# Cross-attention with stacked rows: a stack's rows lie four partitions apart, one copy per half of the head slots

## The chip, the cores and the metric

The kernel runs on one core of one Trainium2 chip. A time is that of one execution on the device in microseconds (us). Before the change it is 339.33 us, the median of 3 runs (333.78 to 339.42).

## What is computed

Eight batches of 256 rows with 256 features go through a gated cross-attention with 16 heads of 16 features, and then through a gated coupling network of three cycles. All of it is float32. Cut to what matters here:

```python
x = x + tanh(g_xattn[0]) * xattn(layernorm(x), ctx, ctx, Wq, bq, Wk, bk, Wv, bv, Wo, bo)
x = x + tanh(g_ffn[0])   * ffn(layernorm(x), ...)          # three cycles, not touched

def xattn(query, key, value, ...):                          # per head, d_k = 16
    q, k, v = proj(query, Wq, bq), proj(key, Wk, bk), proj(value, Wv, bv)
    scores = einsum('bhqd,bhkd->bhqk', q, k) / sqrt(16.0)
    p_attn = softmax(scores, axis=-1)
    return einsum('bhqk,bhkd->bhqd', p_attn, v).reshape(B, S, 256) @ Wo.T + bo
```

## The kernel before

**Scores from stacks.** q and k are each split into a high and a low part in a short float format (q_hi, q_lo, k_hi, k_lo), so that three products of parts give a score at nearly full precision. A head has only 16 features, so the three products are one matmul over stacked rows: q_st holds [q_hi, q_lo, q_hi] and k_st holds [k_hi, k_hi, k_lo], 48 rows in all. Two heads share a tile of 128 partitions: one at partitions 0 to 47, the other at 64 to 111. A tile has 8 slots of such pairs (`j`, 0 to 7), 256 columns each, and there is a ring of three q_st and three k_st tiles (`RING`).

Each score is computed twice. `max_product` (line 578) multiplies the 48 rows, and VectorE takes each row's negative maximum from PSUM. The maxima are split into two parts, transposed on TensorE, copied to max_t by ScalarE, and written by DMA into rows 48 and 49 of each half of q_st (`store_max`, line 334); in k_st these rows are ones. `exp_product` (line 585) then multiplies 50 rows, transposed, so the maximum is already subtracted, and ScalarE takes the exponential. The product with the values follows (`times_values`).

**The stack copies.** The projections leave q_hi, q_lo, k_hi and k_lo in SBUF as [128 partitions, 2 halves of features, 256 columns]. SP copies them from SBUF to SBUF (`stack_part`, lines 304 to 309): for each of the six stacked blocks and each half `c`, one DMA of 128 KB that reads 128 partitions and writes 16 neighbouring partitions with all 8 slots. That is twelve copies per batch. TensorE waits for all twelve at slot 0 (line 606).

**The order of the work.** The kernel is a pipeline written out by hand. `run_steps` goes through steps 1 to 9; in step s batch s is projected and stacked (stage A), batch s-1 has its maxima taken (B), batch s-2 its exponentials (C), batch s-3 its output projection (D), and batch s-4 its transposed state (E). Batches 0 and 1 are projected and stacked ahead of step 1. Each engine runs its own list of instructions in order and waits on semaphores. In a step every engine goes through the slots j = 0 to 7. On TensorE (line 784) a slot is the scores of batches B and C, the value product, and one piece of the other stages: at j 0 and 1 transposes of the context and of x, at j 2 the q projection, at j 3 the k projection, at j 4 the transposed maxima of the first half and the output projection, at j 5 and 6 the value projection. SP's step (line 369) is: the max copies of C's second half, the loads of x and context two batches on, the q copies, the k_hi copies, the max copies of B's first half, the k_lo copies. TensorE starts step s+1 when the stacks of batch s are in, and its first exponentials when the first half's max copies are in.

The stages after the attention (from step 8 on, with the coupling network to the end) use the same engines; the change doesn't touch them, except that the buffers of q_hi to k_lo are used again there after the last stack copies (`split_hi`, line 911).

At the start VectorE fills k_st[0] with ones and GpSimd k_st[1] (line 400) and, behind the first rstd (`zero_rest`, line 406), k_st[2]. The rows of W_q and W_k, and their biases, are loaded in the order (parity of the head, feature, pair of heads), lines 346 and 903.

Of the kernel before, what the change touches and what calls it, by code (L numbers as in the profile page):

```python
# [17 lines left out]
FP32 = mybir.dt.float32  # L18
# [5 lines left out]
P = 128  # L24
B, S, D = 8, 256, 256
H = 16
DK = D // H
# [6 lines left out]
MAX_ROW = 3 * DK  # L34
RING = 3
STACKED = 16 * 6 * C
# [56 lines left out]
def build(nc, x, ctx_in, g_xattn, g_ffn, wq, bq, wk, bk, wv, bv, wo, bo,  # L93
          w1, b1, w2, b2, w3, b3, w4, b4, gw1, gb1, gw2, gb2, gw3, gb3, arange, out):
    with ExitStack() as stack:
# [20 lines left out]
        ones = sb("ones", [P, P])  # L116
        half_neg = sb("half_neg", [P, TC])
# [44 lines left out]
        max_parts = sb("max_parts", [P, 2, C, 2, HC // 2, TC], F32R)  # L162
# [71 lines left out]
        stacked = [sem(f"stacked{u}") for u in range(RING)]  # L234
        max_stored = [sem(f"max_stored{half}") for half in range(2)]
        weight_in = [sem(f"weight_in{i}") for i in range(4)]
        k_ones = [sem(f"k_ones{u}") for u in range(RING)]
        stored = sem("stored")
# [55 lines left out]
        def _(sp):  # L294
# [26 lines left out]
            def stack_keys_hi(at):  # L321
# [4 lines left out]
                stack_part(at, k_st, 0, k_hi)  # L326
                stack_part(at, k_st, 1, k_hi)

            def stack_keys_lo(at):

                sp.wait_ge(k_lo_done, at.count(2, 2))
                stack_part(at, k_st, 2, k_lo)

            def store_max(at, half):

                sp.wait_ge(max_t_copied, at.count(2, half + 1))
                for c in range(C):
                    first = c * GROUP_ROWS + MAX_ROW
                    sp.dma_start(q_st[at.ring][first:first + 2, half * (HC // 2):(half + 1) * (HC // 2), :].bitcast(FP32),  # L339
                                 max_t[half][c * HC * TC:(c + 1) * HC * TC, :].bitcast(FP32)).then_inc(max_stored[half], 16)  # L340
# [3 lines left out]
            for i, bias in enumerate((bq, bk)):  # L344
                for c in range(C):
                    sp.dma_start(bqk[:, i, c:c + 1], bias.rearrange("(h c r a) -> c r h a", c=C, r=DK, a=1)[c],
# [1111 lines left out]
```

## Time and profile before

| | |
|---|---|
| median of 3 runs | 339.33 us (333.78 to 339.42) |
| the profiled execution | 339.76 us |
| its span in the trace | 337.6 us |
| mean granted TensorE clock | 0.87 |
| TensorE busy (matmul) | 266.9 us, 79% |
| VectorE busy | 193.5 us, 57% |
| ScalarE busy | 171.1 us, 51% |
| GpSimd busy | 110.4 us, 33% |
| DMA, SP's queue | 20.26 MB, its packets took 39.5% of 16 engines' span |

The span runs from the first instruction to the last; the execution's time has 2.2 us around it. PE is TensorE, DVE VectorE, ACT ScalarE, POOL GpSimd, SP SyncE; PEq, SPq and so on are the engines' queues. Shares are means over the whole span, which has three parts here: a startup to 31 us, the attention steps to 232 us, and the coupling network. What a part is limited by is read from waits and windows of that part.

### The profile page before, as it was taken

What the parts mean: (1) busy time and instruction counts of PE and PEld (TensorE: products, weight loads), DVE (VectorE), ACT (ScalarE), POOL (GpSimd) and SP (SyncE); (2) the same over time, 40 slices, a digit from 0 to 9 for tenths busy, and PEclk for the clock granted to TensorE, in tenths of its full rate; (3) what the DMA queues carried; (4) which work ended last, traced back from release to release, by engine and by line L of the source; (5) the groups of instructions that cost most, each with busy time, mean ns of one, the idle gap of its engine ahead of it and who ended that gap; (6) DMA issues with size and microseconds to landing.
All of it is one profiled execution on the core that took longest, in us unless ns stands there. A gap on an engine that the chain in (4) does not pass through costs nothing.

```text
span 337.6 us, 5571 instructions
## 1 busy us (share of the span) xinstructions
PE 266.9 (79%) x1916; PEld 179.5 (53%) x1916; DVE 193.5 (57%) x477; ACT 171.1 (51%) x364; POOL 110.4 (33%) x151
## 2 busy tenths in 40 slices
PE   2861369929967978986995995997997898999970
PEld 1651256616745755754663673674655585566530
DVE  6451757944874864773773674746112032988746
ACT  2340005615644654663564564647566644566683
POOL 7100430910331332323314005006509159990000
PEclk9995557976997995996997898999897997999995
DMA  7199971891590690591193095000000000000015
GB/s 188 62 135 160 124 168 64 104 88 38 98 121 4 130 122 4 116 122 16 34 123 38 2 132 59 4 4 1 2 2 0 2 0 0 0 3 0 3 62 187
DMA packets 24571, 21.28 MB, mean 63 GB/s; under 512 B 3776, under 2 KB 24512, under 8 KB 24544
## 3 DMA queue, kind: packets, MB, share of 16 engines
q1 hardware_dynamic: 23440, 20.26, 39.5%
q10 hardware_dynamic: 576, 0.52, 0.6%
q8 instruction: 16, 0.26, 0.4%
q0 software_dynamic: 528, 0.14, 0.3%
q14 instruction: 11, 0.09, 0.1%
HBM read 5.97 MB, written 2.10 MB: 24 GB/s over the span
## 4 chain that ended last, share of the span: by engine, by line
PE 50%; DMA 17%; SPq 17%; DVE 6%; ACT 5%; issue 4%; DVEq 1%; POOL 0%; ACTq 0%
SPq L308 14%; DMA k_st<-k_lo 14%; PE bank L684 8%; PE bank L713 7%; PE bank L551 7%; PE bank L581 6%; PE bank L641 6%; PE bank L545 5%; PE bank L704 3%; PE bank L662 3%; SPq L339 3%; PE bank L589 2%; DMA q_st<-max_t 2%; PE bank L722 2%; DVE neg_max L1197 1%
## 5 line engine op out<-in xcount | busy, mean ns | idle before, releaser
L1197 DVE TENSOR_REDUCE neg_max<-bank 128x2 f32<-128x512 f32 x128 | 82.3, 685 | 63.9 <-PE bank L581 63.9
L1020 ACT ACTIVATE probs<-bank 128x512 f32<-128x512 f32 x128 | 69.6, 599 | 48.6 <-PE bank L589 48.6
L581 PE MATMUL bank<-k_st,q_st 48*128 48x256 f32 x256 | 53.8, 355 | 43.1 <-DMA k_st<-k_lo 33.4
L581 PEld LDWEIGHTS bank<-k_st,q_st 48*128 48x128 f32 x256 | 39.0, 225 | 60.0 <-DMA k_st<-k_lo 36.5
L589 PE MATMUL bank<-q_st,k_st 50*128 50x256 f32 x256 | 51.1, 335 | 2.1 <-ACT probs L1020 2.1
L641 PE MATMUL bank<-probs,v_sl 128*32 128x256 f32 x512 | 45.8, 433 | 0.6 <-ACT probs L1020 0.6
L589 PEld LDWEIGHTS bank<-q_st,k_st 50*128 50x128 f32 x256 | 36.9, 210 | 5.6 <-issue 3.0
L441 POOL TENSOR_TENSOR var_eps<-mean_var_all,eps 128x2 f32<-128x2 f32 x8 | 1.6, 195 | 97.0 <-DVE mean_var_all L1238 97.0
L441 POOL TENSOR_TENSOR var_eps<-mean_var,eps 128x2 f32<-128x2 f32 x8 | 1.6, 195 | 88.7 <-DVE mean_var L1221 88.7
L713 PE MATMUL bank<-v_sl,w_sb 128*128 128x512 f32 x48 | 23.7, 616 | 1.8 <-ACT v_sl L938 1.2
L487 POOL TENSOR_SCALAR xr<-x,mean_var_all,rstd_all 128x256 f32<-128x256 f32 x16 | 21.5, 1352 | 0.0
L551 PE MATMUL bank<-x_t,wqo 128*128 128x256 f32 x64 | 17.5, 421 | 0.0
L478 POOL TENSOR_SCALAR x2n<-x,mean_var_all,rstd_all 128x256 f32<-128x256 f32 x14 | 17.0, 1225 | 0.7
L1227 DVE SCALAR_TENSOR_TENSOR x<-bank,tanh_g,x_b 128x512 f32<-128x512 f32 x8 | 5.9, 743 | 19.1 <-PE bank L551 19.1
L492 POOL TENSOR_SCALAR tw<-xr 128x128 f32<-128x128 f32 x32 | 16.6, 541 | 0.7
L641 PEld LDWEIGHTS bank<-probs,v_sl 128*32 128x32 f32 x512 | 10.6, 113 | 10.5 <-issue 2.5
L1250 DVE RECIPROCAL rden<-bank 128x16 f32<-128x16 f32 x16 | 4.1, 253 | 21.0 <-PE bank L662 21.0
L938 ACT ACTIVATE v_sl<-bank,b_sb 128x512 f32<-128x512 f32 x24 | 15.2, 685 | 0.8 <-PE bank L704 0.7
L551 PE MATMUL bank<-wqo,o_nt 128*128 128x256 f32 x64 | 15.2, 381 | 0.0
L945 ACT ACTIVATE probs<-bank,b_sb 128x512 f32<-128x512 f32 x12 | 8.2, 687 | 13.5 <-PE bank L713 13.5
L551 PEld LDWEIGHTS bank<-x_t,wqo 128*128 128x128 f32 x64 | 12.6, 207 | 4.4 <-issue 2.8
L987 ACT CAST max_t<-bank 32x128 fp32r<-32x128 f32 x16 | 4.0, 253 | 21.4 <-PE bank L652 21.3
(184 smaller groups left out, 529.0 us busy)
## 6 DMA issues: line engine op xcount, KB each, us to landing
q_st<-q_hi SPq DMA_DIRECT2D x32, 128.0 KB, 4.2
k_st<-k_hi SPq DMA_DIRECT2D x32, 128.0 KB, 6.6
x_in<-in_x_dram SPq DMA_DIRECT2D x8, 256.0 KB, 2.9
c_in<-in_ctx_dram SPq DMA_DIRECT2D x8, 256.0 KB, 3.5
q_st<-q_lo SPq DMA_DIRECT2D x16, 128.0 KB, 5.5
k_st<-k_lo SPq DMA_DIRECT2D x16, 128.0 KB, 6.6
out_dram<-x SPq DMA_DIRECT2D x8, 256.0 KB, 2.2
q_st<-max_t SPq DMA_DIRECT2D x32, 8.0 KB
```

The source lines that it names most:

```text
L308: sp.dma_start(stack[at.ring][first:first + DK, :, :].bitcast(FP32), part[:, at.u, c, :].bitcast(FP32)).then_inc(stacked[at.ring], 16)
L478: last = nc.gpsimd.tensor_scalar(x2n[:, t, :], x2[:, d.n(), t, :], mean_all[:, d.n(), t:t + 1], rstd_all[:, d.n(), t:t + 1], ALU.subtract, ...
L487: last = nc.gpsimd.tensor_scalar(xr[:, b, t, :], x2[:, b, t, :], mean_all[:, b, t:t + 1], rstd_all[:, b, t:t + 1], ALU.subtract, ALU.mult)
L545: last = nc.tensor.transpose(psum[:, c * S + t * P:c * S + (t + 1) * P], src[:, t, c * P:(c + 1) * P], ident[:, :])
L551: last = nc.tensor.matmul(psum, lhs_t, rhs, start=(i == 0), stop=(i == len(pairs) - 1))
L581: return nc.tensor.matmul(s1_bank[i][:, t * S:(t + 1) * S], q_st[b.ring][rows, j, t * P:(t + 1) * P], k_st[b.ring][rows, j, :], start=True ...
L589: return nc.tensor.matmul(st_bank[e][:, i * S:(i + 1) * S], k_st[c.ring][rows, 2 * g + i, t * P:(t + 1) * P], q_st[c.ring][rows, 2 * g + i ...
L641: last = nc.tensor.matmul(pv_bank[SLOT * i:SLOT * (i + 1), g % 2 * S:(g % 2 + 1) * S], v_sl[:, c.u, t, 4 * g + i, :], probs[:, j % 2, 2 * ...
L684: last = nc.tensor.matmul(uv_psum(n)[:, :], x_part[p % 2][ci][:, k // TC, k % TC * P:(k % TC + 1) * P], w_part[:, ci, :], start=(i == 0), ...
L713: last = nc.tensor.matmul(l2_bank[:, :], w2_sb[:, ci, :], h1[n % 2][:, ci, :], start=(ci == 0), stop=(ci == C - 1))
L1020: nc.scalar.activation(probs[:, j % 2, 2 * e_row:2 * e_row + 2, :].rearrange("p i s -> p (i s)"), st_bank[e_row][:, :], ACT.Exp, scale=DK ...
L1197: nc.vector.tensor_reduce(neg_max[:, j // 4, i, j % 4, :], s1_bank[i][:, :].rearrange("p (t s) -> p t s", t=TC), AX.X, ALU.max, negate=Tru ...
```

## The change

A stack's rows are interleaved instead of blocked. Stacked row i of feature r lies at partition 64c + 4r + i, so block i is every fourth partition (`i:P:PARTS`). A copy writes 32 partitions, four apart, over both halves of the tile, and 4 of the 8 slots (`o`, 0 or 1). There are still twelve copies of 128 KB per batch. For that the projections' features are ordered so that `o` picks the half of the slots, and the weights and biases are loaded in that order.

The fourth partition of each group is free; the rows at 59 and 63 (and 123 and 127) take the two parts of the maxima. Row 59 lies inside the 63 rows that `max_product` multiplies now, so it must be zero while the maxima are taken: one more DMA per batch (2 partitions x 2048 columns) writes zeros there, and all three q_st tiles are zeroed once at the start. `exp_product` takes 64 rows.

TensorE waits for the stacks by half of the slots, at j 0 and at j 4. For batches 0 and 1 the copies of the first half all come before those of the second. In the steps all q copies, then all k copies, then the max copies of the first half.

```diff
-MAX_ROW = 3 * DK
+PARTS = 4
+MAX_ROWS = (GROUP_ROWS - 5, GROUP_ROWS - 1)
-STACKED = 16 * 6 * C
+STACKED = (16 * 7, 16 * 6)
...
-            def stack_part(at, stack, i, part):
-                for c in range(C):
-                    first = c * GROUP_ROWS + i * DK
-                    sp.dma_start(stack[at.ring][first:first + DK, :, :].bitcast(FP32),
-                                 part[:, at.u, c, :].bitcast(FP32)).then_inc(stacked[at.ring], 16)
+            def stack_part(at, stack, i, part, o):
+                sp.dma_start(stack[at.ring][i:P:PARTS, o * HC // 2:(o + 1) * HC // 2, :].bitcast(FP32),
+                             part[:, at.u, o, :].bitcast(FP32)).then_inc(stacked[at.ring][o], 16)
-            def stack_queries(at):
-                if at.base >= RING:
-                    sp.wait_ge(st_ready, at.back(RING).count(16, 16))
+            def stack_queries(at, blocks):
+                if 0 in blocks:
+                    if at.base < RING:
+                        sp.wait_ge(q_zeroed[at.ring], 1)
+                    else:
+                        sp.wait_ge(st_ready, at.back(RING).count(16, 16))
+                    sp.wait_ge(zeros_done, 1)
+                    sp.dma_start(q_st[at.ring][MAX_ROWS[0]:P:GROUP_ROWS, :, :].bitcast(FP32), zeros[:, :, :]).then_inc(stacked[at.ring][0], 16)
                 sp.wait_ge(q_hi_done, at.count(2, 2))
-                stack_part(at, q_st, 0, q_hi)
-                stack_part(at, q_st, 2, q_hi)
+                for o in blocks:
+                    stack_part(at, q_st, 0, q_hi, o)
+                    stack_part(at, q_st, 2, q_hi, o)
                 sp.wait_ge(q_lo_done, at.count(2, 2))
-                stack_part(at, q_st, 1, q_lo)
+                for o in blocks:
+                    stack_part(at, q_st, 1, q_lo, o)
...
             for n in range(2):
-                stack_queries(At(n))
-                stack_keys_hi(At(n))
-                stack_keys_lo(At(n))
+                for o in range(C):
+                    stack_queries(At(n), (o,))
+                    stack_keys(At(n), (o,))
                 load(At(n + 2))
...
-                    stack_queries(a)
-                    stack_keys_hi(a)
+                    stack_queries(a, range(C))
+                    stack_keys(a, range(C))
                 if b:
                     store_max(b, 0)
-                if a:
-                    stack_keys_lo(a)
...
-            nc.gpsimd.memset(k_st[1][:, :, :].bitcast(FP32), 1.0).then_inc(k_ones[1], 1)
+            nc.gpsimd.memset(zeros[:, :, :], 0.0).then_inc(zeros_done, 1)
+            nc.gpsimd.memset(q_st[1][:, :, :].bitcast(FP32), 0.0).then_inc(q_zeroed[1], 1)
...
             def zero_rest():
                 pool.wait_ge(rstd_done, 1)
+                nc.gpsimd.memset(k_st[1][:, :, :].bitcast(FP32), 1.0).then_inc(k_ones[1], 1)
+                nc.gpsimd.memset(q_st[2][:, :, :].bitcast(FP32), 0.0).then_inc(q_zeroed[2], 1)
...
             def max_product(b, j, i, t):
-                rows = slice(i * GROUP_ROWS, i * GROUP_ROWS + MAX_ROW)
+                rows = slice(i * GROUP_ROWS, (i + 1) * GROUP_ROWS - 1)
...
             def exp_product(c, j, e, i):
-                rows = slice(e * GROUP_ROWS, e * GROUP_ROWS + MAX_ROW + 2)
+                rows = slice(e * GROUP_ROWS, (e + 1) * GROUP_ROWS)
...
-                if b and j == 0:
-                    pe.wait_ge(stacked[b.ring], b.count_of_ring(STACKED))
+                if b and j % 4 == 0:
+                    pe.wait_ge(stacked[b.ring][j // 4], b.count_of_ring(STACKED[j // 4]))
...
             input_statistics(At(0))
+            nc.vector.memset(q_st[0][:, :, :].bitcast(FP32), 0.0).then_inc(q_zeroed[0], 1)
             normalize_input(At(0))
```

Three places show what moves. The first is SP's queue in a step (here batch 2; q_st_51 and k_st_54 are its stacks, q_st_50 is batch 1's, max_t the maxima). Before:

```order
L308 DMA q_st_51<-q_hi 16x8x256 x4
L308 DMA q_st_51<-q_lo 16x8x256 x2
L308 DMA k_st_54<-k_hi 16x8x256 x4
L339 DMA q_st_50<-max_t 2x8x128 x2
L308 DMA k_st_54<-k_lo 16x8x256 x2
```

And with the change:

```order
L321 DMA q_st_51<-zeros 2x2048
L310 DMA q_st_51<-q_hi 32x4x256 x4
L310 DMA q_st_51<-q_lo 32x4x256 x2
L310 DMA k_st_54<-k_hi 32x4x256 x4
L310 DMA k_st_54<-k_lo 32x4x256 x2
L346 DMA q_st_50<-max_t 2x8x128 x4
```

The k_lo copies have moved ahead of the max copies, and one copy of zeros stands first. (The last row of the changed one counts the next step's two max copies too.)

The second is SP's queue at the start, for batch 0 (q_st_49, k_st_52). Before:

```order
L308 DMA q_st_49<-q_hi 16x8x256 x4
L308 DMA q_st_49<-q_lo 16x8x256 x2
L308 DMA k_st_52<-k_hi 16x8x256 x4
L308 DMA k_st_52<-k_lo 16x8x256 x2
```

And with the change, up to the end of the first half; four rows like the last four follow for the second half:

```order
L321 DMA q_st_49<-zeros 2x2048
L310 DMA q_st_49<-q_hi 32x4x256 x2
L310 DMA q_st_49<-q_lo 32x4x256
L310 DMA k_st_52<-k_hi 32x4x256 x2
L310 DMA k_st_52<-k_lo 32x4x256
```

The first half of the slots has all of its rows after six copies and the zeros.

The third is GpSimd's list at the start. Before:

```order
L398 MEMSET eps 128x2
L400 MEMSET k_st_53 128x2048
L441 TENSOR_TENSOR var_eps<-mean_var,eps 128x2
L443 TENSOR_TENSOR rstd<-var_eps,half_neg 128x2
L408 MEMSET k_st_54 128x2048
L409 MEMSET w_col 128x2
```

And with the change:

```order
L403 MEMSET eps 128x2
L405 MEMSET zeros 2x2048
L406 MEMSET q_st_50 128x2048
L449 TENSOR_TENSOR var_eps<-mean_var,eps 128x2
L451 TENSOR_TENSOR rstd<-var_eps,half_neg 128x2
L414 MEMSET k_st_53 128x2048
L415 MEMSET q_st_51 128x2048
L416 MEMSET k_st_54 128x2048
L417 MEMSET w_col 128x2
```

Two memsets stand ahead of the first rstd where one stood, and three behind it where one stood.

## Rows read from the trace of the kernel before

**Rows 1.** The page's chain of work that ended last, by line.
```profile
SPq L308 14%; DMA k_st<-k_lo 14%; PE bank L684 8%; PE bank L713 7%; PE bank L551 7%; PE bank L581 6%; PE bank L641 6%; PE bank L545 5%; PE bank L704 3%; PE bank L662 3%; SPq L339 3%; PE bank L589 2%; DMA q_st<-max_t 2%; PE bank L722 2%; DVE neg_max L1197 1%
```

**Rows 2.** Waits of PE: who waited for whom: us in total, times, longest.
```profile
PE bank L581 <- DMA k_st<-k_lo: 33.4, 7, 8.3
...
PE bank L581 <- DMA q_st<-max_t: 2.7, 1, 2.7
```

**Rows 3.** Timeline of PE, first scores of steps: start, us, line, count, [idle before, releaser].
```profile
30.67 0.80 PE L581 MATMUL bank<-k_st,q_st 48*128 48x256 f32 x4 [8.26 <-DMA k_st<-k_lo]
...
49.92 0.55 PE L581 MATMUL bank<-k_st,q_st 48*128 48x256 f32 x1 [2.66 <-DMA q_st<-max_t]
...
76.07 0.58 PE L581 MATMUL bank<-k_st,q_st 48*128 48x256 f32 x1 [6.07 <-DMA k_st<-k_lo]
...
102.98 0.54 PE L581 MATMUL bank<-k_st,q_st 48*128 48x256 f32 x1 [4.24 <-DMA k_st<-k_lo]
...
106.88 0.38 PE L581 MATMUL bank<-k_st,q_st 48*128 48x256 f32 x1
...
107.11 0.28 PE L581 MATMUL bank<-k_st,q_st 48*128 48x256 f32 x1
107.11 0.39 PE L589 MATMUL bank<-q_st,k_st 50*128 50x256 f32 x2
107.24 0.28 PE L581 MATMUL bank<-k_st,q_st 48*128 48x256 f32 x1
...
128.24 0.58 PE L581 MATMUL bank<-k_st,q_st 48*128 48x256 f32 x1 [3.48 <-DMA k_st<-k_lo]
...
208.47 0.38 PE L581 MATMUL bank<-k_st,q_st 48*128 48x256 f32 x1 [3.64 <-DMA k_st<-k_lo]
```

**Rows 4.** Windows: from:to, busy of each engine (count), granted PE clock, DMA share, GB/s.
```profile
20.00:30.00 10.00, 2.40 (x16) 1.87 (x14) 2.34 (x5) 1.68 (x4) 0.00 (x0) 0.73 1.15 121
46.00:47.00 1.00, 1.00 (x7) 0.74 (x6) 0.28 (x1) 0.43 (x1) 0.00 (x0) 0.50 1.16 322
104.00:106.00 2.00, 2.00 (x14) 1.09 (x13) 1.06 (x2) 1.48 (x3) 0.00 (x0) 0.50 0.00 0
118.00:120.00 2.00, 2.00 (x20) 1.08 (x19) 0.88 (x3) 0.75 (x3) 0.00 (x0) 1.00 1.15 130
```

**Rows 5.** Timeline of SP's queue, one copy's issue and the next, steps 2 and 4.
```profile
59.58 2.54 SPq L308 DMA_DIRECT2D q_st<-q_hi  x4
...
109.11 0.47 SPq L301 DMA_DIRECT2D c_in<-in_ctx_dram  x1
113.36 2.54 SPq L308 DMA_DIRECT2D q_st<-q_hi  x4
...
120.35 1.37 SPq L339 DMA_DIRECT2D q_st<-max_t  x2
```

**Rows 6.** Issue to landing, line 308 (stack copies), then line 297 (x_in).
```profile
DMA to landing us min/median/max: 3.3/5.9/13.2
...
DMA to landing us min/median/max: 2.5/2.9/13.3
```

**Rows 7.** Timeline of the startup on DVE, POOL and SP; the last row is step 1's end.
```profile
1.36 1.76 DVE L1134 MEMSET k_st<- 128x2048 f32 x1 [0.38 <-issue]
1.60 1.80 POOL L400 MEMSET k_st<- 128x2048 f32 x1
5.93 3.04 DVE L1272 TENSOR_SCALAR xn<-x_in,mean_var,rstd 128x256 f32<-128x256 f32 x2 [1.11 <-POOL rstd L443]
5.95 1.80 POOL L408 MEMSET k_st<- 128x2048 f32 x1
...
15.53 2.60 SPq L308 DMA_DIRECT2D q_st<-q_hi  x4
...
23.31 0.88 DVE L1243 SCALAR_TENSOR_TENSOR k_lo<-bank,bqk,k_hi 128x256 fp32r<-128x256 f32 x2 [0.72 <-ACT k_hi L930]
...
47.30 1.29 DVE L1197 TENSOR_REDUCE neg_max<-bank 128x2 f32<-128x512 f32 x2 [1.01 <-PE bank L581]
```

More of the change, by code:

```diff
@@ L116, in build @@
         ones = sb("ones", [P, P])
+        zeros = sb("zeros", [2, HC, S])
         half_neg = sb("half_neg", [P, TC])
@@ L161, in build @@
         neg_max = sb("neg_max", [P, 2, C, HC // 2, TC])
-        max_parts = sb("max_parts", [P, 2, C, 2, HC // 2, TC], F32R)
+        max_parts = sb("max_parts", [P, 2, 2, C, HC // 2, TC], F32R)
         max_t = [sb(f"max_t{half}", [2 * HC * TC, P], F32R) for half in range(2)]
@@ L233, in build @@
         c_loaded = [sem(f"c_loaded{u}") for u in range(2)]
-        stacked = [sem(f"stacked{u}") for u in range(RING)]
+        stacked = [[sem(f"stacked{u}{o}") for o in range(C)] for u in range(RING)]
         max_stored = [sem(f"max_stored{half}") for half in range(2)]
@@ L237, in build @@
         k_ones = [sem(f"k_ones{u}") for u in range(RING)]
+        q_zeroed = [sem(f"q_zeroed{u}") for u in range(RING)]
+        zeros_done = sem("zeros_done")
         stored = sem("stored")
@@ L325, in stack_keys_hi @@
                 sp.wait_ge(k_hi_done, at.count(2, 2))
-                stack_part(at, k_st, 0, k_hi)
-                stack_part(at, k_st, 1, k_hi)
-            def stack_keys_lo(at):
+                for o in blocks:
+                    stack_part(at, k_st, 0, k_hi, o)
+                    stack_part(at, k_st, 1, k_hi, o)
                 sp.wait_ge(k_lo_done, at.count(2, 2))
-                stack_part(at, k_st, 2, k_lo)
+                for o in blocks:
+                    stack_part(at, k_st, 2, k_lo, o)
             def store_max(at, half):
                 sp.wait_ge(max_t_copied, at.count(2, half + 1))
[L337 to L340, printed above, removed]
+                for i in range(2):
+                    sp.dma_start(q_st[at.ring][MAX_ROWS[i]:P:GROUP_ROWS, half * (HC // 2):(half + 1) * (HC // 2), :].bitcast(FP32),
+                                 max_t[half][i * HC * TC:(i + 1) * HC * TC, :].bitcast(FP32)).then_inc(max_stored[half], 16)
             load(At(0))
@@ L345, in _ @@
                 for c in range(C):
-                    sp.dma_start(bqk[:, i, c:c + 1], bias.rearrange("(h c r a) -> c r h a", c=C, r=DK, a=1)[c],
+                    sp.dma_start(bqk[:, i, c:c + 1], bias.rearrange("(o h c r a) -> o c r h a", o=C, c=C, r=DK, a=1)[c],
                                  allow_slow_non_contiguous=True).then_inc(bias_in, 16)
@@ L652, in transpose_max @@
                 nc.tensor.transpose(psum[0:2 * HC * TC, 0:P],
-                                    max_parts[:, half, :, :, :, :].bitcast(FP32).rearrange("p c a h t -> p (c a h t)"),
+                                    max_parts[:, half, :, :, :, :].bitcast(FP32).rearrange("p a c h t -> p (a c h t)"),
                                     ident[:, :]).then_inc(max_tp_ready, 1)
@@ L902, in _ @@
                 for c in range(C):
[L903 removed]
+                    act.dma_start(w_raw[:, i, c, :], w.rearrange("(o h c r) i -> o c r h i", o=C, c=C, r=DK)[c]).then_inc(weight_in[i], 16)
             def copy_weight(i, psum):
@@ L914, in split_hi @@
                     for last in (B - 3, B - 2, B - 1):
-                        act.wait_ge(stacked[last % RING], At(last).count_of_ring(STACKED))
+                        for o in range(C):
+                            act.wait_ge(stacked[last % RING][o], At(last).count_of_ring(STACKED[o]))
                 else:
@@ L1205, in split_max @@
                 nm = neg_max[:, half, :, :, :].rearrange("p c h t -> p c (h t)")
-                hi, lo = (max_parts[:, half, :, i, :, :].rearrange("p c h t -> p c (h t)") for i in range(2))
+                hi, lo = (max_parts[:, half, i, :, :, :].rearrange("p c h t -> p c (h t)") for i in range(2))
                 dve.wait_ge(s1_maxed, at.count(16, 8 * (half + 1)))
```

3 lines of the change are left out of this document (1 added, 2 removed).

## The prediction

> **What bounds the kernel now.** I read the page's chain of work first: 14% of the span is SP issuing the stack copies of line 308 and another 14% is the last of them, k_st<-k_lo, landing [rows 1]. The list of TensorE's waits says where that ends: 33.4 us in seven waits on this copy, the longest of all its waits, and one of 2.7 us on a max copy [rows 2]. The timeline puts each wait ahead of the first scores of a step [rows 3]: 8.26 us at step 1 (30.67), 2.66 at step 2 (49.92, the max copy), 6.07 at step 3, 4.24 at step 4, 3.48 at step 5, 3.64 at step 8; steps 5 to 7 take 26.7 us each on average. So in steps 2 to 7 two loops of nearly one length run: TensorE's own work, and q projected, then copied, then landed. The second is longer, and it sets the end.
>
> Why is it longer? The windows show the DMA engines full (share 1.15) while only stack copies run, and then they move 121 and 130 GB/s; full of loads to 128 partitions (46 to 47 us) they move 322 GB/s [rows 4]. A copy is 128 KB, so 131072 B / 121 GB/s = 1.08 us each, against 0.645 us to issue one (2.54 us for four, and the gap behind) [rows 5]. In step 4 the first is issued at 113.36 and the last has landed at 128.24, when TensorE goes on: 14.9 us = 12 x 1.08 + 1.9. The queue drains more slowly than SP fills it.
>
> The waits cost a second time. TensorE's granted clock is 0.50 at 104 to 106, after a wait of 4.24 us, and 1.00 at 118 to 120, when TensorE is busy 2.00 of 2.00 us [rows 4]: full speed is the 2.4 GHz level, the other 1.2.
>
> **The change part by part.** *Copies.* Still twelve of 128 KB, each now into 32 partitions that lie four apart over the whole tile, where before it was 16 neighbours. Their rate isn't in the trace. One bound is 121 GB/s, nothing gained; the other is the 322 GB/s of the loads to all 128 partitions, 0.41 us. A copy now ends in the same spread of partitions as those loads, so I take a value near them, 0.4 to 0.6 us, under the issue interval: the queue no longer fills, and the last copy lands one unloaded landing after its issue. That landing is 2.5 us at the least for x_in and 3.3 for a stack copy, which has its own 1.08 us in it [rows 6]; I take 2.5 and keep 3.3.
>
> The Trainium skill bears on this. Its page "SBUF — State Buffer" (section "Door 1: The DMA port swizzle") says that the rate follows the SBUF ports that the partitions reach, four of sixteen for partitions 0 to 15, all for a spread over 128, with 104 GB/s measured for the first. The trace's 121 to 130 is a little above that figure and speaks for the rule; no row shows SBUF copied to SBUF on all ports. By the page's 436 GB/s a copy would take 0.30 us, and the sum would stay, since issue is then the limit; if the rule didn't hold for copies out of SBUF, the third rival below would come.
>
> *Order on SP.* The copies with the first half come 1st, 2nd, 5th, 7th, 8th and 11th in a step, and the max copies of the other batch, which stood ahead of k_lo, now stand behind all twelve. In step 4 the copies begin 10.38 us after the step's start [rows 3, 5]. The first half's last one is issued 10 x 0.645 = 6.45 us later and has landed 8.95 after the first issue. Of the two max copies (0.685 each) [rows 5] the second is issued 12 x 0.645 + 0.7 = 8.4 after it and has landed at 10.9 (11.7 with the upper landing). So the max copy is late next, not the stacks.
>
> *Zero rows.* One copy of 2 x 2048 per batch. Its nearest row is the max copy's 0.69 us; it stands between the c_in load (over at 109.58) and the first q_hi copy (113.36) [rows 5], where SP only waits: 0. Without that cover 0.69 x 7 = 5 us.
>
> *Waits.* TensorE waits for half 0 at j 0 and for half 1 at j 4; behind the second stands the rest of the step, and half 1 was issued 0.645 us after half 0, with four j's of work between: 0. ScalarE's wait in split_hi comes after the same copies: 0. SP's waits for the zeros come after memsets that are long over: 0.
>
> *Products of 63 and 64 rows.* At full clock a 48-row product starts with one of 50 rows, at 107.11 both, and the next pair 0.13 us later [rows 3]: the two halves of the rows run side by side. 63 and 64 rows still end at the border between the halves, so I take 0. If pairs no longer ran side by side, each of a j's four would cost 0.13 more: 0.52 us, in 8 j's of 7 steps 29 us.
>
> *Startup.* VectorE gets a memset (1.76) ahead of xn, GpSimd one more ahead of rstd and two more behind it, 1.80 each [rows 7]. Ahead of rstd they end at 3.40 + 1.80 = 5.2, some 0.3 later than rstd's first step began, so three memsets run from about 6.3 to 8.1, 9.9 and 11.7. The first xn pair took 3.04 us beside the one memset that stands there now and began with it. I let each of the two wait out one memset: they end at 10.1 instead of 8.97, 1.2 us later (at the least 0.7, which VectorE's memset leaves of 1.76 behind the 1.1 that xn waits now; 4.3, if xn waits out more than all three). The copies then begin at 15.53 + 1.2 = 16.7. Six of them are the first half, so the last is issued at 19.9 and lands by 23.2. VectorE can take the first max when its low parts of k are over, at 24.19 + 1.2 = 25.4; now it takes it when the first scores are over, at 30.67 + 0.80 = 31.47: 6.1 earlier. Step 2 then starts without its 2.66 us, but not before the first of VectorE's last two reductions is over (47.30 + 0.65, 0.7 behind 47.26): 2.0 more. The max copy would come in time, just: 35 issues of 0.645 from 16.7, and 2.5, is 41.8; step 2 starts at 49.92 - 8.1 = 41.8. Startup gains **8.1**. Weight and bias loads have the same bytes and rows in another order: 0.
>
> **The sum**, step by step. TensorE's own time in step 4 is 17.9 us from j 1 (106.88) to the end of its work (128.24 - 3.48), and 3.90 for j 0 at half clock [rows 3]. At full clock j 0 is 1.95 at the least; with ScalarE and VectorE no faster I take 2.4. Own time is **20.3**. The max copy's loop at full clock is 10.38 - 1.5 + 10.9 = 19.8 (20.6 by the upper landing). They nearly tie, so I add 0.5 for what is left of waiting: 20.8 a step.
> - Steps 3 to 7 take 132.4 (76.07 to 208.47), then 5 x 20.8 = 104.0: 28.4 less.
> - Step 2 takes 26.15. Its own work is 26.15 - 6.07 = 20.1 (it stays at the low clock that step 1 leaves), the copies' loop 59.58 - 49.92 + 10.9 = 20.6: 5.6 less.
> - Step 8 has no copies behind it, and from step 9 on the change touches nothing: 0 (a little more, where step 8 too begins at full clock).
>
> 8.1 + 28.4 + 5.6 = 42.1. The profiled execution took 339.76 us, 0.4 above the median of the runs: 339.8 - 42.1 = **298 us**.
>
> **The rivals.**
> *The clock still falls.* The waits shrink, but what is left (the max copy, or a reduction that VectorE has late) is enough to drop the clock each step. For it: no row shows how short a wait still leaves the clock up. Against it: late in a step, where TensorE never waits for half a microsecond, it is full. Then the waits ahead of steps 3 to 8, 33.4 - 8.3 = 25.1 in all, go but for 6 x 0.5, nothing comes from the clock, and with the startup it's 339.8 - 22.1 - 8.1 = **310**.
> *Products lose their overlap*: 298 + 29 = **327**.
> *The copies don't get faster*, because the limit is in the 1 KB pieces or in reading SBUF, not in where they go. For it: no row shows SBUF to SBUF above 130. Against it: the loads reach 322 on the same queue of the same DMA engines [rows 4]. Then a step saves one copy (the 11th, not the 12th, is waited for), 1.08 x 6, and startup loses 1.2, since the queue stays full up to the max copy that step 2 waits for: **335**.
> *The scattered copies are slower.* A copy of c us leaves 11c instead of 12 x 1.08 = 12.96 in six steps, and 24c instead of 25.9 until step 2. With 1.2 for the startup it's slower than before by 2% from c = 1.21 (108 GB/s); at 1.3 us it gives 339.8 + 66 x 1.3 - 77.8 + 24 x 1.3 - 25.9 + 1.2 = **354**. For it: a copy's rows are 4 KB pieces in twice as many partitions instead of 8 KB ones. Against it: ten us of copies alone, from 20 to 30, held 121 GB/s, and nothing in the windows is slower.
>
> **How the numbers follow.** Forecast 0.66: by itself 288 (own time 19.8 and no wait left, 5 x 1.0 + 1, and step 1 at full clock, some 3) to 304 (the upper landing, 0.8 in six steps, and the startup's 4.3). Clock 0.18, overlap 0.04, rate unchanged 0.08, slower copies 0.04. The range takes the first two with their edges, 285 to 316; the last three and a tail of the forecast are left out, 2 in 10. Within 2% (about what a measurement here can tell) means 333 to 346.6: that is the unchanged rate, less its fast edge, 0.06. Slower 0.04, faster 0.90.
>
> **What would show it.** Right: windows with copies alone at about 200 GB/s (128 KB per 0.645 us) with a DMA share below 1; TensorE's waits on k_st<-k_lo gone from steps 3 to 8 and at most 1 us on q_st<-max_t in their place; the clock at 1.00 through the starts of steps 4 to 8; step 1 beginning at 24 to 25 us and steps 20 to 21 us apart. Wrong: a full DMA share at 122 GB/s (copies not faster), scores of a j that take over 1 us at full clock (overlap), xn at 12 us or later (startup), or steps that end on a row of VectorE or ScalarE, which I've taken to keep up because they never hold TensorE up at full clock now.

## The result and the profile after

The changed kernel takes **293.68 us** (median of 4 runs, 292.03 to 295.72), the kernel before 338.53 beside it (4 runs, 333.78 to 339.42). Ratios here are of means that leave out runs over 1.5% above the fastest of their kernel; this one is 0.875, with a 95% interval of 0.862 to 0.888. The forecast was 298, with a range of 285 to 316. The profiled execution spans 291.6 us where it was 337.6, at a mean granted clock of 0.94 where it was 0.87.

The copies first. The page's row of SP's queue (packets, MB, share of 16 engines' span), and from the DMA issues by line two of the four kinds of stack copy (count, KB each, median us from issue to landing):

```profile
q1 hardware_dynamic: 23472, 20.39, 21.0%
...
q_st<-q_hi SPq DMA_DIRECT2D x32, 128.0 KB, 2.1
k_st<-k_lo SPq DMA_DIRECT2D x16, 128.0 KB, 2.1
```

Nearly the same bytes (20.39 MB for 20.26; the zeros are new) hold the DMA engines for 21.0% of a shorter span; it was 39.5%. A copy lands 2.1 us after its issue where the median was 5.9 [rows 6]. The windows (busy time and count of PE, PEld, DVE, ACT and POOL, then granted clock, DMA share, GB/s): the first two hold stack copies and little else, the third is the start of step 5, the last three are step 4, step 8 and what comes behind it.

```profile
28.00:32.00 4.00, 1.19 (x8) 0.63 (x6) 3.49 (x9) 0.00 (x0) 1.00 (x3) 0.50 0.60 207
94.00:101.00 7.00, 7.00 (x68) 4.69 (x67) 5.26 (x10) 4.55 (x10) 0.75 (x1) 1.00 0.60 206
104.00:106.00 2.00, 2.00 (x23) 1.24 (x21) 1.46 (x5) 2.00 (x6) 2.00 (x3) 1.00 0.00 0
83.00:103.00 20.00, 20.00 (x194) 13.94 (x194) 16.67 (x42) 13.14 (x29) 8.04 (x10) 1.00 0.32 109
165.00:186.00 21.00, 20.55 (x174) 13.79 (x174) 13.94 (x30) 13.10 (x30) 3.66 (x4) 1.00 0.01 3
186.00:291.00 105.00, 86.14 (x496) 54.27 (x494) 52.32 (x167) 64.52 (x137) 48.85 (x62) 0.93 0.06 21
```

With copies alone the share is 0.60 at 206 GB/s, where it was 1.15 at 121 to 130 [rows 4]: the queue no longer fills, and a copy moves in the time that SP takes to issue the next. In step 4 TensorE is busy for 20.00 of 20.00 us at full clock.

TensorE's waits (us in total, times, longest) and the first scores of the steps:

```profile
PE bank L589 <- DVE neg_max L1206: 8.1, 5, 2.7
...
PE bank L589 <- DMA q_st<-max_t: 2.5, 1, 2.5
```

```profile
22.46 0.50 PE L589 MATMUL bank<-k_st,q_st 63*128 63x256 f32 x4
...
42.24 0.55 PE L589 MATMUL bank<-k_st,q_st 63*128 63x256 f32 x1 [2.53 <-DMA q_st<-max_t]
...
62.86 0.35 PE L589 MATMUL bank<-k_st,q_st 63*128 63x256 f32 x1 [0.51 <-issue]
...
82.86 0.35 PE L589 MATMUL bank<-k_st,q_st 63*128 63x256 f32 x1 [0.18 <-issue]
103.40 0.35 PE L589 MATMUL bank<-k_st,q_st 63*128 63x256 f32 x1 [0.18 <-issue]
...
165.04 0.35 PE L589 MATMUL bank<-k_st,q_st 63*128 63x256 f32 x1 [0.18 <-issue]
```

No wait on a stack is left in this execution, where seven took 33.4 us [rows 2]; a second profile of the same kernel (e0_after_again) has one, of 0.65 us at step 3. One wait on a max copy remains, at step 2. `issue` stands where the profile shows nothing that was waited for. The wait on neg_max is step 1, in which VectorE's maxima set the pace. From the starts, against those of before [rows 3], the span's 46.0 us are made up of: up to step 2's start 49.92 - 42.24 = 7.7; step 2 26.15 - 20.62 = 5.5; steps 3 to 7 132.4 - 102.2 = 30.2; from step 8 on (337.6 - 208.47) - (291.6 - 165.04) = 2.6.

### The profile page after: what moved, and what is told of

The parts are those of the page before. It is cut to its first block, busy times and chain, and to the rows that moved or that the text cites. A ratio compares the mean times of both kernels' runs of the same rounds, so it can differ in the third digit from the quotient of the medians.

```text
span 291.6 us, 5597 instructions
## 1 busy us (share of the span) xinstructions
PE 250.4 (86%) x1916; PEld 169.3 (58%) x1916; DVE 194.3 (67%) x478; ACT 169.2 (58%) x364; POOL 115.7 (40%) x154
## 3 DMA queue, kind: packets, MB, share of 16 engines
q1 hardware_dynamic: 23472, 20.39, 21.0%
## 4 chain that ended last, share of the span: by engine, by line
PE 76%; SPq 7%; DVE 5%; ACT 5%; issue 3%; DMA 3%; DVEq 1%; ACTq 0%
PE bank L559 17%; PE bank L649 11%; PE bank L589 10%; PE bank L692 9%; PE bank L721 8%; PE bank L553 6%; SPq L310 5%; PE bank L597 5%; PE bank L712 3%; PE bank L670 2%; PE bank L730 2%; DMA q_st<-max_t 2%; ACT probs L1029 1%; DVE k_lo L1270 1%; DVE x L1387 1%
## 5 line engine op out<-in xcount | busy, mean ns | idle before, releaser
L589 PE MATMUL bank<-k_st,q_st 63*128 63x256 f32 x256 | 49.1, 328 | 12.1 <-DVE neg_max L1206 8.1
L589 PEld LDWEIGHTS bank<-k_st,q_st 63*128 63x128 f32 x256 | 34.9, 201 | 28.1 <-issue 16.0
L597 PE MATMUL bank<-q_st,k_st 64*128 64x256 f32 x256 | 47.3, 316 | 2.2 <-ACT probs L1029 2.2
L649 PE MATMUL bank<-probs,v_sl 128*32 128x256 f32 x512 | 41.8, 398 | 0.6 <-ACT probs L1029 0.6
L597 PEld LDWEIGHTS bank<-q_st,k_st 64*128 64x128 f32 x256 | 33.4, 191 | 5.6 <-issue 3.0
L559 PE MATMUL bank<-x_t,wqo 128*128 128x256 f32 x64 | 16.6, 404 | 0.0
L464 POOL TENSOR_SCALAR xn<-x_in,mean_var,rstd 128x256 f32<-128x256 f32 x12 | 14.6, 1226 | 0.6
L721 PEld LDWEIGHTS bank<-v_sl,w_sb 128*128 128x128 f32 x48 | 8.1, 189 | 11.4 <-issue 6.7
```

What stands on the lines that cost most here:

```text
L559: last = nc.tensor.matmul(psum, lhs_t, rhs, start=(i == 0), stop=(i == len(pairs) - 1))
L589: return nc.tensor.matmul(s1_bank[i][:, t * S:(t + 1) * S], q_st[b.ring][rows, j, t * P:(t + 1) * P], k_st[b.ring][rows, j, :], start=True ...
L597: return nc.tensor.matmul(st_bank[e][:, i * S:(i + 1) * S], k_st[c.ring][rows, 2 * g + i, t * P:(t + 1) * P], q_st[c.ring][rows, 2 * g + i ...
L649: last = nc.tensor.matmul(pv_bank[SLOT * i:SLOT * (i + 1), g % 2 * S:(g % 2 + 1) * S], v_sl[:, c.u, t, 4 * g + i, :], probs[:, j % 2, 2 * ...
L721: last = nc.tensor.matmul(l2_bank[:, :], w2_sb[:, ci, :], h1[n % 2][:, ci, :], start=(ci == 0), stop=(ci == C - 1))
```

## The experiments

**Which property of the copies matters.** The change does two things to a copy at once: it writes twice as many partitions with half as much in each, and it spreads them over the tile. The first experiment keeps the spacing of four and goes back to 16 partitions with all eight slots (in one half of the tile; the heads' order follows, and TensorE waits for all twelve copies at slot 0; these lines are left out here):

```diff
-                sp.dma_start(stack[at.ring][i:P:PARTS, o * HC // 2:(o + 1) * HC // 2, :].bitcast(FP32),
+                sp.dma_start(stack[at.ring][o * GROUP_ROWS + i:(o + 1) * GROUP_ROWS:PARTS, :, :].bitcast(FP32),
...
```

> The changed kernel, with copies that write 16 partitions, four apart, in one half of the tile, and all 8 slots (as many partitions, and as many KB in each, as in the kernel before); weights in the order of before; TensorE waits for all twelve at slot 0. Theory 'where the rows go sets the rate' (the copy reaches twice as many neighbourhoods as 16 neighbours do): copies alone move about 200 GB/s, the DMA share stays under 1, no waits on the stacks from step 3 on, and only the start is later (all twelve copies are waited for, some 2 us): 294 to 297 us. Rival 'sixteen partitions, or 8 KB in one, set the rate': DMA share 1.15 at 121 GB/s again, waits of 3 to 6 us ahead of each step: 325 to 336 us.

Measured: 296.45 us, ratio 0.878 (0.870 to 0.887). The second keeps 32 partitions and half the slots and makes them neighbours (zeros and maxima go to the rows behind them; the right scores are left out):

```diff
-                sp.dma_start(stack[at.ring][i:P:PARTS, o * HC // 2:(o + 1) * HC // 2, :].bitcast(FP32),
+                sp.dma_start(stack[at.ring][32 * i:32 * (i + 1), o * HC // 2:(o + 1) * HC // 2, :].bitcast(FP32),
...
```

> The changed kernel with copies into 32 neighbouring partitions (0 to 31, 32 to 63, 64 to 95) and 4 slots; zeros and maxima go to rows 122 to 127. The stacks hold the wrong rows, so this leaves out the right scores; the instructions and their sizes are the same. Theory 'where the rows go': 32 neighbours reach fewer places than 32 four apart, but more than 16 neighbours, so the share at about 200 GB/s lies between that of the changed kernel (0.55 to 0.7) and 1.15, and the time is 292 to 297. Rival 'neighbours are slow as such': share 1.15 at 121 GB/s, 325 to 336 us.

Measured: 310.58 us (one run). Windows with copies alone, first of the 16 that lie apart, then of the 32 neighbours:

```profile
31.00:35.00 4.00, 1.12 (x10) 0.62 (x6) 2.79 (x5) 0.00 (x0) 0.00 (x0) 0.50 0.82 201
```

```profile
30.00:34.00 4.00, 1.88 (x9) 1.10 (x9) 3.41 (x10) 0.26 (x1) 2.86 (x4) 0.50 1.14 164
```

And the waits that end at the scores, in the same order:

```profile
PE bank L589 <- DMA k_st<-k_lo: 3.8, 2, 3.0
```

```profile
PE bank L589 <- DMA q_st<-max_t: 12.7, 6, 5.0
...
PE bank L589 <- DMA k_st<-k_lo: 4.5, 2, 3.9
```

The spread is what takes a copy under the issue interval, and the 8 KB in a partition don't hold it back: 16 rows four apart leave the engines unfilled at 201 GB/s, a copy landing in 2.5 us, while 16 neighbours fill them at 121 and 32 neighbours at 164. The count isn't nothing: 32 neighbours move more than 16, and 32 four apart over both halves have a lower share (0.60) than 16 in one half (0.82); no run parts the count from the second half there. My time for the 32 neighbours, 292 to 297, was too low: I had the share between the two, but not that the queue would be full and the waits come back, with steps 2 to 7 of 21.9 to 24.5 us.

These two bear on a rule. The Trainium skill's page "SBUF — State Buffer" (section "Door 1: The DMA port swizzle") takes the rate from the number of SBUF ports that the partitions reach. By its table 16 rows four apart in one half and 32 neighbours in one half reach the same eight ports. The runs have them apart, 201 GB/s at a share of 0.82 against 164 at 1.14; so that count alone doesn't give the rate of these copies, though it does put the change ahead of the kernel before.

**Is the order on SP worth anything?** The kernel before, with k_lo ahead of the max copies:

```diff
                     stack_keys_hi(a)
+                    stack_keys_lo(a)
                 if b:
                     store_max(b, 0)
-                if a:
-                    stack_keys_lo(a)
```

> The kernel before with only SP's order changed: the k_lo copies ahead of the max copies of the other batch. Theory 'the DMA queue is full, the order on SP costs nothing': the last copy lands no earlier, since the max copies are only 8 KB: 336 to 341 us, the waits on k_st<-k_lo 32 to 34 us. Rival 'SP's issue sets the landing': 1.4 us less in each of six steps, 331 us, and waits near 25 us.

Measured: 339.69 us (one run). The time is as I had it; the wait on k_lo isn't, since most of it goes over to the max copies. The waits change names only, 35.3 us in all where 33.4 and 2.7 stood [rows 2]:

```profile
PE bank L580 <- DMA q_st<-max_t: 20.9, 6, 4.1
PE bank L580 <- DMA k_st<-k_lo: 14.4, 2, 8.3
```

And the other way round, the changed kernel with the max copies ahead of k_lo again:

```diff
...
+                if first_max:
+                    store_max(first_max, 0)
                 sp.wait_ge(k_lo_done, at.count(2, 2))
...
-                    stack_keys(a, range(C))
-                if b:
+                    stack_keys(a, range(C), b)
+                elif b:
                     store_max(b, 0)
```

> The changed kernel with the two max copies of the other batch put back ahead of k_lo, as the kernel before had them. In step 4 the second max copy's issue ends at 101.14 and step 5 starts at 103.40 with no wait on it; the other way round the last k_lo is issued there and lands 2.1 us after its issue, which is before the start too. Theory (nothing on SP is late any more, so the order that I named as what is late next costs nothing): 293.7, within 0.5 us. Rival (the max copy is what ends the loop, as the prediction said): up to 1.2 us in each of six steps less, or the same loss where k_lo is late: 287 to 300.

Measured: 295.94 us (293.91 to 296.64), ratio 0.878 (0.872 to 0.885). The median is 2.2 above the 293.7 that I expected; the interval holds the changed kernel's 0.875. Its profiled execution is 2.9 us longer than the changed kernel's, and all of it is there by step 2: the q projections of steps 2 to 5 start at 51.94, 71.52, 91.68 and 112.23, against 49.02, 68.74, 88.88 and 109.43, so 2.9, 2.8, 2.8 and 2.8 later. VectorE's xn, told of below, took 4.95 us there instead of 3.27, which accounts for 1.7 of it. In the steps the order shows no cost, on a full queue or an unfilled one.

**How much slack has SP, and does a short wait drop the clock?** Extra copies of 128 KB go into a buffer that nobody reads yet, behind the stacks of each batch, and TensorE waits for them with the stacks: eight, then four.

```diff
                     stack_keys(a, range(C))
+                    for d in range(8):
+                        sp.dma_start(uv_2[d % 4:P:PARTS, d // 4 * 2:d // 4 * 2 + 2, :],
+                                     k_lo[:, a.u, 1, :].bitcast(FP32)).then_inc(stacked[a.ring][0], 16)
...
```

> The changed kernel with eight copies more in each of steps 2 to 7 (128 KB each, into a buffer that is not in use, behind k_lo and ahead of the max copies); TensorE waits for them too at slot 0. In a step the copies begin 8.9 us after its start; the last of 20 is issued at 21.2 and lands at 23.3, the max copy at about 24.2. Theory 'a wait costs twice': TensorE waits 3 to 4 us ahead of each step, the clock falls to half at its start, the copies begin later by 1.5 to 2.5 us, and a step takes 25.5 to 27: 293 + 6 x 5.5 = 322 to 331 us. Rival 'the clock has no part': a step takes 24.2, 315 us, and the granted clock stays at 1.00.

> As e4_more_8, with four extra copies a batch instead of eight. There the copies began 10.3 us after the step's start and the next step began 15.9 us later. Half of the extra issues less is 2.84 (8 took 5.69): 13.0. So if the clock stays up, the copies begin 8.9 us into the step as in the changed kernel, a step is 21.9 us with a wait of some 1.4 us on the max copy, and the total 293.7 + 6 x 1.4 = 302. If a wait of 1.4 us is enough to have the clock fall, the copies begin at 10.3, a step is 23.3 and the total 310. I have no row for a wait of this length; 302 is my guess, since the changed kernel's waits of 0.2 to 0.5 us leave the clock at 1.00.

Measured: 336.01 us with eight (one run), 314.03 (311.76 to 317.1; ratio 0.932, 0.924 to 0.940) with four. In the profiled execution with eight, steps start at 70.06, 96.25 and 122.67, 26.3 us apart, as the first theory has it; later steps take up to 27.9, and the total is above its 322 to 331. The clock is already low when a step begins:

```profile
96.25 0.55 PE L592 MATMUL bank<-k_st,q_st 63*128 63x256 f32 x1 [4.83 <-DMA q_st<-max_t]
```

```profile
96.00:98.00 2.00, 1.75 (x16) 1.16 (x16) 0.95 (x2) 0.92 (x2) 0.00 (x0) 0.50 0.00 0
```

With four the waits ahead of steps 3 to 8 are 3.30, 2.46, 1.95, 2.09, 1.27 and 1.68 us. Behind the second the first products still run at full clock; then the clock goes:

```profile
91.08 0.35 PE L592 MATMUL bank<-k_st,q_st 63*128 63x256 f32 x1 [2.46 <-DMA q_st<-max_t]
```

```profile
88.00:91.00 3.00, 0.62 (x10) 0.14 (x8) 1.99 (x8) 0.99 (x3) 2.82 (x4) 1.00 0.39 135
91.00:94.00 3.00, 2.92 (x25) 2.00 (x25) 1.39 (x3) 2.06 (x4) 1.87 (x3) 0.80 0.00 0
94.00:98.00 4.00, 4.00 (x37) 2.66 (x40) 2.73 (x6) 2.16 (x5) 0.00 (x0) 0.72 0.31 101
98.00:104.00 6.00, 6.00 (x54) 4.42 (x52) 4.92 (x14) 3.55 (x8) 3.04 (x4) 1.00 0.18 61
```

Behind the third it stays up, while in e2_32_neighbours it falls behind a shorter one, of 1.72 us at 115.08 (the second window):

```profile
114.73 0.35 PE L592 MATMUL bank<-k_st,q_st 63*128 63x256 f32 x1 [1.95 <-DMA q_st<-max_t]
116.00:118.00 2.00, 2.00 (x25) 1.58 (x25) 1.39 (x4) 1.79 (x5) 0.58 (x1) 1.00 0.00 0
```

```profile
116.00:118.00 2.00, 2.00 (x16) 1.63 (x9) 0.88 (x2) 1.66 (x4) 1.17 (x2) 0.55 0.03 8
```

So a short wait may drop the clock or not, and its length alone doesn't tell which. Where the clock falls, a wait costs more than its length: with eight copies steps 2 to 7 take 160.6 us instead of 122.8, 27.9 of the 37.8 more are waits, and the other 9.9 go with the lower level. I had guessed waits of 1.4 us that leave the clock up (302). They were longer, it fell behind three of the six, and the time is above the other branch (310) too. The run with four also says how near the changed kernel stands to the edge: four copies more on SP in a step, 3.3 us of issue, cost 18.2 us between the profiled executions.

**What the parts at the start are worth.** The changed kernel once more (293.67 us, ratio 0.874, 0.869 to 0.879), and beside it on the same chip with one wait for both halves at j 0:

```diff
-                if b and j % 4 == 0:
-                    pe.wait_ge(stacked[b.ring][j // 4], b.count_of_ring(STACKED[j // 4]))
+                if b and j == 0:
+                    for o in range(C):
+                        pe.wait_ge(stacked[b.ring][o], b.count_of_ring(STACKED[o]))
```

> The changed kernel itself, to compare the next three with on one chip: 292 to 295 us.

> The changed kernel, but TensorE waits for both halves of the stacks at slot 0. Theory 'the half waits help at the start alone': step 1 starts when the twelfth copy has landed, about 24.9 instead of 22.5, VectorE's first maximum 1.5 us later, of which step 2's start, which waits for a max copy, keeps 0 to 1.5; nothing in the steps: 0 to 1.5 us more than the changed kernel. Rival 'they help in each step': 0.65 us in each of steps 2 to 8, 4 us more.

Measured: 293.89 us, ratio 0.875 (0.869 to 0.881). The waits by halves are worth 0.2 us, within the spread: in the profile (of a run of 299.72 us) step 1 first waits 2.5 us for the second half's k_lo, and step 2's wait on the max copy is gone in exchange.

That remaining wait of step 2 in the changed kernel has five loads of the network's weights ahead of it on SP, issued from 34.11 to 36.72. The last of them, and from the chain that ended last the max copy's way to its landing:

```profile
36.24 0.48 SPq L367 DMA_DIRECT2D gw_sb<-in_L_ffn_gc_w_dram  x1
```

```profile
37.35 4.79 DMA q_st<-max_t
```

One edit puts them ahead of the first copies:

```diff
+            load_params()
+
             for n in range(2):
                 for o in range(C):
                     stack_queries(At(n), (o,))
                     stack_keys(At(n), (o,))
                 load(At(n + 2))
-            load_params()
```

> The changed kernel with the coupling network's parameter loads issued ahead of batch 0's copies, where SP is idle, instead of ahead of the first max copies. Theory 'step 2 waits for the max copy because it is issued and lands behind these loads': the 2.5 us wait on q_st<-max_t at step 2's start goes, VectorE's reduction sets it 0.7 us later: 1.5 to 2 us less than the changed kernel. Rival 'the loads of x and context ahead of it are enough': less than 0.5 us.

Measured: 291.43 us over six runs, ratio 0.864 (0.857 to 0.871). Four of them (289.22 to 293.01, median 289.80) are below every run of the changed kernel on the same chip (293.10 to 294.89), 3.9 less by the medians; the other two took 294.32 and 297.16. The wait on the max copy is gone and step 2 starts at 40.67 instead of 42.24. That is the 1.5 to 2 that I expected. More came with it: in the profile, of its fastest run, step 2 is at full clock where the changed kernel's first profile has it at half, so its q projection starts at 45.98 instead of 49.02. The same window of the changed kernel and of this one:

```profile
42.00:46.00 4.00, 3.76 (x25) 2.93 (x29) 2.07 (x4) 2.31 (x5) 0.00 (x0) 0.50 0.00 0
```

```profile
42.00:46.00 4.00, 3.72 (x41) 1.98 (x39) 4.00 (x9) 3.38 (x8) 0.00 (x0) 1.00 0.17 35
```

A further edit on top of it puts VectorE's memset behind the low part of the first context, and GpSimd's three behind xn instead of behind rstd:

```diff
-                pool.wait_ge(rstd_done, 1)
+                pool.wait_ge(xn_done, 1)
...
-            nc.vector.memset(q_st[0][:, :, :].bitcast(FP32), 0.0).then_inc(q_zeroed[0], 1)
             normalize_input(At(0))
...
             split_context(At(0))
+            nc.vector.memset(q_st[0][:, :, :].bitcast(FP32), 0.0).then_inc(q_zeroed[0], 1)
```

> The one before, and the new memsets out of the way of the first xn: VectorE's memset of q_st[0] behind split_context(0), GpSimd's three behind xn(0). Theory 'the memsets hold the first xn up by about 3 us': xn is done at 6.7 to 7 us instead of 10.05 and the copies begin 2 to 2.8 us earlier: 3.5 to 4.8 us less than the changed kernel in all. Rival 'the start is bound elsewhere' (weights, GpSimd's second rstd behind its memsets): less than 1 us beside the run with the early loads.

Measured: 291.32 us, ratio 0.867 (0.862 to 0.872), so nothing beyond the loads. Yet the start did gain. The first xn takes 0.74 us, and step 2 starts at 38.80, 1.9 earlier. Where that went shows in windows of step 2; the second one is to be held against the last one above, of the kernel with the early loads:

```profile
38.00:40.00 2.00, 1.19 (x10) 0.88 (x11) 1.75 (x9) 0.77 (x3) 0.00 (x0) 1.00 0.01 0
42.00:46.00 4.00, 4.00 (x30) 2.04 (x28) 2.74 (x6) 2.25 (x4) 0.00 (x0) 0.50 0.45 139
```

The clock is up when step 2 begins and falls behind it. Four us at half clock hold 30 matmuls where they held 41. The q projection of step 2 starts at 46.23 against 45.98, those of steps 3 and 5 at 66.58 and 107.28 against 65.56 and 106.27: the lead of 1.9 has become a lag of 1.0 by step 3 and stays.

Was it TensorE's gaps in step 1 that dropped the clock? The last run fills step 1's gaps with repeats of its scores into banks that nobody reads:

```diff
                     max_product(b, j, 1, 1).then_inc(s1_ready, 1)
+                    if j < 5:
+                        pe.wait_ge(w_t_copied, 4)
+                        for again in range(8):
...
+                            nc.tensor.matmul(st_bank[i][:, t * S:(t + 1) * S],
+                                             q_st[b.ring][rows, j, t * P:(t + 1) * P], k_st[b.ring][rows, j, :],
+                                             start=True, stop=True)
```

> e8_memsets_later, and behind the scores of each of the first five j's of step 1 TensorE repeats two rounds of them (8 products) into the two banks of the second scores, which nobody reads before step 2 writes them; the output is the same. The kernel e8 began step 2 1.9 us earlier than e5 and ended no earlier: its TensorE came into step 2 at a granted clock of 1.00, which fell to 0.50 from about 41.5 to 47 us while TensorE was busy, and the first 13.2 us of e5's step 2 took 16.1 in e8. Theory (TensorE's low load in step 1, a fifth to two fifths busy, has the clock fall, and this takes back what the start gained): with the gaps of step 1 filled its j's are 1.94 us apart instead of 2.23 and step 2 runs at full clock, so 1.2 + 2.9 = about 4 us less than e8, 287 us. Rival (something else ends step 2, such as the copies or the max copy): 291, as e8; and if the repeats hold up the scores behind them, 292 to 294.

Measured: 290.63 us (290.19 to 292.5), ratio 0.866 (0.861 to 0.870): no difference from the kernel that it fills, by the ratios. From the third slot on the gaps shrank to 0.9 and 0.6 us, and the clock was low all the same, in step 1 and in step 2 (which starts at 40.26):

```profile
28.00:34.00 6.00, 4.57 (x37) 3.55 (x34) 5.17 (x12) 0.23 (x1) 3.31 (x5) 0.50 0.64 203
42.00:46.00 4.00, 4.00 (x26) 2.22 (x24) 3.10 (x7) 2.05 (x5) 0.00 (x0) 0.50 0.11 24
```

So this theory isn't confirmed, nor ruled out, since the gaps weren't filled whole. That the half clock in step 2 takes back the start's 1.9 us is read from the windows; what would keep it up there stays open.

## Why the prediction was right, step by step

- **The copies' rate: right.** I took 0.4 to 0.6 us a copy, under the issue interval. The windows show 128 KB per issue at 206 GB/s with a share of 0.60; 0.64 us x 0.60 / 1.15, by the full share of before, is 0.33 us, an estimate a little below my bounds. Landing was 2.1 us where I took 2.5. That it's the spread that does it, e1 and e2 show.
- **What is late next: half right.** In step 4 the copies begin 91.78 - 82.86 = 8.9 us after the start, as I had it, and the second max copy is issued last:

```profile
91.78 3.00 SPq L310 DMA_DIRECT2D q_st<-q_hi  x4
...
98.71 1.25 SPq L310 DMA_DIRECT2D k_st<-k_lo  x2
100.00 1.14 SPq L346 DMA_DIRECT2D q_st<-max_t  x2
```

  It isn't waited for at 103.40: TensorE has no gap in this step but 0.18 us ahead of the next one's scores, for which the profile shows no release. Such a copy alone lands sooner than the 2.5 us that I took; the chain of e4_more_4, which does wait for it, has

```profile
89.25 1.74 DMA q_st<-max_t
```

  Here the second is issued at 100.59, so it is in at about 102.3, 0.9 ahead of the end of TensorE's own work at 103.22 (an estimate from these rows). So it's TensorE's own work that ends a step, by a small margin, and the order of k_lo and the max copies is worth nothing (e6).
- **A step's time: 0.3 to 0.8 too long.** I had 20.3 of own work and added 0.5 for waiting. Steps 4 to 7 take 20.54 each (82.86 to 165.04, by four), 20.36 without the gap of 0.18; step 3 takes 20.0: 102.2 instead of my 104.0. The own work was right, and the mis-sized term is the 0.5: ahead of steps 4 to 8 no copy is waited for.
- **The clock: right.** It is 1.00 from 62 to 186 us, and no wait ahead of steps 3 to 8 is longer than 0.51 us. The rival (310) had it fall behind waits of 0.5; the shortest one ahead of these steps behind which a run here has it fall is 1.71 us (e2).
- **Zero rows and waits by halves: right.** In step 4 the zeros are issued at 87.88, and SP then waits for q_hi until 91.78. e3 has the halves at 0.2 us.
- **Step 2: right in size, 20.62 against 20.6.** Its own work is 20.1, as I had it, and the next step starts 10.9 us after the copies begin (51.93 to 62.86), as I had it too. But the profile names no release for the 0.51 behind the own work, and the second profile of this kernel has the step at 19.9, so the last tenths are luck.
- **Startup: 7.7 against 8.1, by other terms.** Memsets and xn went as forecast (the pair over at 10.00 where I had 10.1):

```profile
5.05 1.76 DVE L1334 MEMSET q_st<- 128x2048 f32 x1 [0.37 <-issue]
6.73 3.27 DVE L1281 TENSOR_SCALAR xn<-x_in,mean_var,rstd 128x256 f32<-128x256 f32 x2
...
15.65 1.27 SPq L310 DMA_DIRECT2D q_st<-q_hi  x2
...
24.24 1.27 DVE L1206 TENSOR_REDUCE neg_max<-bank 128x2 f32<-128x512 f32 x2
```

  The copies began at 15.65 instead of 16.7, and the first maximum came at 24.24 instead of 25.4, so 1.1 was gained there. That is chance: in the second profile, with the same end of xn, the copies begin at 16.66 and the first maximum comes at 25.25, as forecast. Step 1 began at 22.46 and, in the second profile, at 23.48, both ahead of the 24 to 25 that I had named as a sign. What I had wrong shows in both, the max copy of step 2, which I let come just in time with a landing of 2.5 us. It landed 4.8 us after its issue, behind five weight loads, and TensorE waited 2.53; in the second profile:

```profile
16.66 1.27 SPq L310 DMA_DIRECT2D q_st<-q_hi  x2
...
42.70 0.35 PE L589 MATMUL bank<-k_st,q_st 63*128 63x256 f32 x1 [1.99 <-DMA q_st<-max_t]
```

  So in the first profile two misses of 1.1 and 1.5 us nearly cancelled, which is luck; e5 takes the second one out.
- **Products of 63 and 64 rows: right.** They still start side by side, and the next pair 0.13 us behind:

```profile
106.15 0.28 PE L589 MATMUL bank<-k_st,q_st 63*128 63x256 f32 x1
106.16 0.39 PE L597 MATMUL bank<-q_st,k_st 64*128 64x256 f32 x2
106.28 0.28 PE L589 MATMUL bank<-k_st,q_st 63*128 63x256 f32 x1
```

- **From step 8 on: mis-sized.** I took 0 ("a little more, where step 8 too begins at full clock") and it gave 2.6. Half of it is step 8, which began at the lower level before and is at 1.00 now. The other half lies behind: from the row of its first exponentials alone (at 232.73 before, at 188.02 now) to the end it is 104.9 us before and 103.6 after. The mean clock is 0.91 there before and 0.93 now; no run parts what else may stand in it. The windows before:

```profile
208.00:212.00 4.00, 3.53 (x25) 2.09 (x27) 1.78 (x4) 1.93 (x4) 0.60 (x1) 0.61 0.00 0
230.00:337.00 107.00, 88.44 (x502) 56.13 (x500) 52.68 (x169) 64.34 (x138) 49.21 (x62) 0.91 0.06 21
```

The 298 was 4.3 us above the median. Of the spans, 46.0 us went where my terms add up to 42.1: 2.6 more from step 8 on and 1.8 more from the 0.5 a step, 0.5 less at the startup and step 2.

## What to carry to other kernels

Before counting the bytes of a copy inside SBUF, look at a window in which only such copies run: here a full DMA share at 120 GB/s, where loads reach 322, went with a pattern of partitions that was the limit, as e1 and e2 showed. Rows that lie apart cost an order of features in the weights, memsets at the start and one small copy a batch. Take a wait away and it's gone for good only if what is late next has room: here the max copies had about 0.9 us (the estimate above), and 3.3 us more on SP in a step cost 18 in all through waits and the lower clock. A start made earlier can be lost again when TensorE's clock falls behind it (e8, read from the windows).

## What the runs showed of the hardware

- Equal bytes into equal numbers of partitions differ by where these lie: 32 four apart 206 GB/s at a share of 0.60, 32 neighbours 164 at 1.14; 16 four apart 201 at 0.82 (186 at 0.68 from 96.5 to 103.5 us, in a step), 16 neighbours 121 at 1.15.
- VectorE's xn pair (tensor_scalar) takes 0.74 us when GpSimd writes nothing beside it, and 2.3 (e7) to 4.95 beside its memsets. Its end is tied to theirs: in the changed kernel it's over at 10.00, behind GpSimd's memset that ends at 9.85; in e6's profile at 11.73, behind the next, which ends at 11.59. Its own start doesn't tell which it will be: it began at 6.73 and 6.78 there, and at 7.03 in e3, where it was over at 10.0. Step 1 starts at 22.46 in the changed kernel's profile and at 25.0 in e6's; xn isn't all of that, since the second profile, with xn over at 10.00, has it at 23.48. VectorE's own memset takes 1.76 in every run, however it lies to GpSimd's. The Trainium skill's page "SBUF — State Buffer" (section "Who interferes with whom") has VectorE's tensor_scalar, in its faster modes, and GpSimd share a pair of ports that one of them holds for a whole instruction; the times here agree with that.
- The clock can fall behind a wait or in it: after one of 2.46 us the first products still ran at the upper level, and it then fell though TensorE was busy (0.80 from 91 to 94 us, 0.72 from 94 to 98); after one of 4.83 it was at 0.50 with the first products. Ahead of steps 3 to 8, waits of 1.27 to 1.68 us left it up in e4_more_4 and e2; of 1.71, 1.72 and 1.73 (e2, e3) it fell behind each; behind 1.95 it stayed.
- A max copy's issue on SP takes 0.50 us (median of 32, up to 0.55) in the changed kernel and 0.65 (0.60 to 0.77) before, with the same bytes. No run here tells why.
